# Weights of a routed FFN and a query projection prepared inside the preceding attention loop

## What was changed

The routed FFN's weights get memory of their own (`RoutedWeights`), made before the first attention. `wo_raw`, which holds wq1 and later the second attention's output weights, is also made before it. The first attention's short-lived tiles (its weights, flat q and k, xn, lnw, the staging of wk1 and wv1) are cut out of these two memories. Once they are dead, twenty pieces of 128x512 f32 (12 of wq1, 4 of wA, 4 of wB) are loaded in turn into two halves of the memory of `aT`, and GpSimd scales and splits each, two pieces after each spare piece from the third on; wR and the keys are loaded whole, before the pieces. In the routed FFN all loads, all splits and the waits for them go.

```diff
 def attention0(..., wo_raw, wq1, ffn):
...
-    FIRST, PIECE = 2, 6
+    FIRST, PIECE, PER = 2, 6, 2
...
-        wq, wk, wv = (sb(n, [P, 2, DC, w], F16) for n, w in (("wqT", L.DO), ("wkT", L.KV), ("wvT", L.KV)))
+        flats, smalls = lent(wo_raw), lent(ffn.raw)
+        wq = flats(2 * DC * L.DO).rearrange("p (s c n) -> p s c n", s=2, c=DC)
+        wk, wv = (smalls(2 * DC * L.KV).rearrange("p (s c n) -> p s c n", s=2, c=DC) for _ in range(2))
...
-        q_flat = sb("q_flat", [P, 2, L.NQ, QL], F16)
-        k_flat = sb("k_flat", [P, 2, CTX], F16)
+        q_flat = flats(2 * L.NQ * QL).rearrange("p (s m n) -> p s m n", s=2, m=L.NQ)
+        k_flat = flats(2 * CTX).rearrange("p (s n) -> p s n", s=2)
...
-        aT = sb("aT", [P, 2, CO, QL], F16)
-        xn = sb("xn", [P, TT, D], F32)
+        aT_raw = sb("aT", [P, 2 * CO * QL], F16)
+        aT = aT_raw[:, :].rearrange("p (s c q) -> p s c q", s=2, c=CO)
+        piece_in = aT_raw[:, :].bitcast(F32).rearrange("p (b n) -> p b n", b=2)
+        xn = flats(2 * TT * D).bitcast(F32).rearrange("p (t n) -> p t n", t=TT)
...
+        later = [(a["wq1"][c * P:(c + 1) * P, n:n + D], [wq1[:, s, c, n:n + D] for s in range(2)], L1.sq)
+                 for c in range(DC) for n in range(0, wq1.shape[3], D)]
+        later += [(a["wA"][c * P:(c + 1) * P, :], [ffn.wa[:, s, c, :] for s in range(2)], ffn.SW) for c in range(DC)]
+        later += [(a["wB"][c * P:(c + 1) * P, :], [ffn.wb[:, s, c, :] for s in range(2)], ffn.SW) for c in range(ffn.NBC)]
...
             sp.wait_ge(s_ones1, 16)
+            sp.dma_start(ffn.wr_in[:, :, :], by_chunk(a["wR"])).then_inc(s_keys, 16)
+            sp.dma_start(ffn.keys[:, :], a["keysT"]).then_inc(s_keys, 16)
+            for k, (src, _, _) in enumerate(later):
+                wait(sp, s_split, k - 1)
+                sp.dma_start(piece_in[:, k % 2, :], src).then_inc(s_piece[k % 2], 16)
...
+            def scaled(src, dst, scale):
+                settled(pool.tensor_scalar(dst[0], src, scale, 0.0, ALU.mult, ALU.add))
+                settled(pool.tensor_scalar(src, src, scale, 0.0, ALU.mult, ALU.add))
+                return pool.tensor_tensor(dst[1], src, dst[0], ALU.subtract)
+
+            def piece(k):
+                pool.wait_ge(s_piece[k % 2], 16 * (k // 2 + 1))
+                scaled(piece_in[:, k % 2, :], *later[k][1:]).then_inc(s_split, 1)
+                pool.wait_ge(s_split, k + 1)
...
                 ins.then_inc(s_fs, 1)
+                if f == FIRST - 1:
+                    pool.wait_ge(s_kq, 2 * NKQ)
+                    pool.wait_ge(s_red, FILLS)
+                    pool.wait_ge(s_vc, len(VCH))
+                    pool.wait_ge(s_keys, 32)
+                    settled(scaled(ffn.wr_in[:, :, :], [ffn.wr[:, s, :, :] for s in range(2)], ffn.SW))
+                if f >= FIRST:
+                    for k in range((f - FIRST) * PER, min((f - FIRST + 1) * PER, len(later))):
+                        piece(k)
             pool.wait_ge(s_fs, len(spare))
+            pool.wait_ge(s_split, len(later))
...
+def routed_ffn(nc, x_sb, ident32, w, late, tag):
...
         @block.sync
-            for n, (dst, src) in enumerate(((wr32, wR), (wa32, wA), (wb32, wB))):
-                sp.dma_start(dst[:, :, :], src.rearrange("(c p) n -> p c n", p=P)).then_inc(s_in[n], 16)
-            sp.dma_start(keys[:, :], keysT).then_inc(s_in[3], 16)
-            for c in range(DC):
-                sp.dma_start(wq1_in[:, c, :], wQ[c * P:(c + 1) * P, :]).then_inc(s_wq1[c], 16)
...
         @block.gpsimd
-            for c in range(DC - 1):
-                pool.wait_ge(s_wq1[c], 16)
-                pool.tensor_scalar(wq1[:, 0, c, :], wq1_in[:, c, :], scale1, 0.0, ALU.mult, ALU.add).then_inc(s_wq1_step, 1)
...
-                pool.tensor_tensor(wq1[:, 1, c, :], wq1_in[:, c, :], wq1[:, 0, c, :], ALU.subtract)
...
         @block.scalar
-            high(0)
...
-            high(1, halves[0])
...
-            high(1, halves[1])
...
-            high(2)
-            act.wait_ge(s_wq1[DC - 1], 16)
-            act.activation(wq1[:, 0, DC - 1, :], wq1_in[:, DC - 1, :], ACT.Copy, scale=scale1).then_inc(s_hi, 1)
...
         @block.vector
-            low(0, 1)
...
-            low(1, 2, halves[0])
...
-            low(1, 3, halves[1])
...
-            low(2, 4)
...
-            dve.wait_ge(s_hi, 5)
-            dve.scalar_tensor_tensor(wq1[:, 1, DC - 1, :], wq1_in[:, DC - 1, :], scale1, wq1[:, 0, DC - 1, :], ALU.mult,
-                                     ALU.subtract)
...
         @block.tensor
-            pe.wait_ge(s_lo, 1)
...
-            pe.wait_ge(s_in[3], 16)
...
-            pe.wait_ge(s_lo, 3)
...
-            pe.wait_ge(s_lo, 4)
```

More of the change, by code:

```diff
@@ L63, in wait, with lent, take, attention0 @@
         eng.wait_ge(sem, value)
+def lent(raw):
+    at = [0]
+    def take(n):
+        at[0] += n
+        return raw[:, at[0] - n:at[0]]
+    return take
 def chunks(n, step):
     return [(a, min(step, n - a)) for a in range(0, n, step)]
-def attention0(nc, L, x_sb, id32, id16, a, hT, wkv1, k1_raw, v1_raw, k1, v1, ones, L1, early):
+def attention0(nc, L, x_sb, id32, id16, a, hT, wkv1, k1_raw, v1_raw, k1, v1, ones, L1, early, wo_raw, wq1, ffn):
     G, R, T, CO, HD, VW = L.G, L.R, L.T, L.CO, L.HD, 32
@@ L163, in attention0 @@
         attn = sb("attn", [P, TT, L.DO], F32)
-        aT = sb("aT", [P, 2, CO, QL], F16)
-        xn = sb("xn", [P, TT, D], F32)
+        aT_raw = sb("aT", [P, 2 * CO * QL], F16)
+        aT = aT_raw[:, :].rearrange("p (s c q) -> p s c q", s=2, c=CO)
+        piece_in = aT_raw[:, :].bitcast(F32).rearrange("p (b n) -> p b n", b=2)
+        xn = flats(2 * TT * D).bitcast(F32).rearrange("p (t n) -> p t n", t=TT)
         o_sb = sb("o", [P, QL], F32)
-        lnw = sb("lnw", [P, D], F32)
-        w1_in = sb("w1_in", [P, DC * L1.KV], F32)
+        lnw = smalls(2 * D).bitcast(F32)
+        w1_in = smalls(2 * DC * L1.KV).bitcast(F32)
         pair_in = sb("pair_in", [P, 2, BANK], F32)
@@ L207, in attention0 @@
         s_f, s_fc, s_fs = sem("spare"), sem("spare_taken"), sem("spare_split")
+        s_piece, s_split, s_keys = [sem(f"piece_in{n}") for n in range(2)], sem("piece_split"), sem("ffn_keys_in")
         s_a, s_ahi, s_alo, s_y = sem("attn_turned"), sem("aT_hi"), sem("aT_lo"), sem("y")
@@ L738, in _, with __init__ @@
                         ins.then_inc(s_y, 1)
-def routed_ffn(nc, x_sb, ident32, wA, wB, wR, keysT, wQ, wq1, late, scale1, tag):
-    E, RANK, RD, SCALING = 64, 8, 16, 2.0
+class RoutedWeights:
+    E, RANK, RD, SW = 64, 8, 16, 64.0
     NB = E * RANK
     NBC = NB // P
-    SW = 64.0
-    NEG = -3.0e38
+    def __init__(self, nc, stack):
+        sb = lambda name, shape, dt: stack.enter_context(nc.sbuf_tensor(f"f0_{name}", shape, dt))
+        self.raw = sb("w", [P, 2 * DC * self.NB + 2 * self.NBC * D], F16)
+        n = 2 * DC * self.NB
+        self.wa = self.raw[:, 0:n].rearrange("p (s c n) -> p s c n", s=2, c=DC)
+        self.wb = self.raw[:, n:n + 2 * self.NBC * D].rearrange("p (s c n) -> p s c n", s=2, c=self.NBC)
+        self.wr = sb("wr", [P, 2, DC, self.RD], F16)
+        self.wr_in, self.keys = sb("wr_in", [P, DC, self.RD], F32), sb("keys", [self.RD, self.E], F32)
+def routed_ffn(nc, x_sb, ident32, w, late, tag):
+    E, RANK, RD, NBC, SW = w.E, w.RANK, w.RD, w.NBC, w.SW
+    wr, wa, wb, keys = w.wr, w.wa, w.wb, w.keys
+    SCALING, NEG = 2.0, -3.0e38
     ctx = ExitStack()
@@ L754, in routed_ffn @@
     with ctx:
[L755 to L761, removed]
         xn = sb("xn", [P, TT, D], F32)
@@ L779, in routed_ffn @@
         blocks = lambda bank: psum[:, bank, :].rearrange("p (c n) -> p c n", n=P)
[L781 to L784, removed]
         s_var, s_std, s_xn, s_xT, s_xhi, s_xlo = (sem(n) for n in ("var", "std", "xn", "xT", "xhi", "xlo"))
@@ L788, in routed_ffn @@
         block = ctx.enter_context(nc.Block())
-        pairs = ((wr32, wr), (wa32, wa), (wb32, wb))
-        halves = slice(0, DC // 2), slice(DC // 2, DC)
         late.use(psum, (2, 3))
-        @block.sync
-        def _(sp):
-            for n, (dst, src) in enumerate(((wr32, wR), (wa32, wA), (wb32, wB))):
-                sp.dma_start(dst[:, :, :], src.rearrange("(c p) n -> p c n", p=P)).then_inc(s_in[n], 16)
-            sp.dma_start(keys[:, :], keysT).then_inc(s_in[3], 16)
-            for c in range(DC):
-                sp.dma_start(wq1_in[:, c, :], wQ[c * P:(c + 1) * P, :]).then_inc(s_wq1[c], 16)
-        @block.gpsimd
-        def _(pool):
-            for c in range(DC - 1):
-                pool.wait_ge(s_wq1[c], 16)
-                pool.tensor_scalar(wq1[:, 0, c, :], wq1_in[:, c, :], scale1, 0.0, ALU.mult, ALU.add).then_inc(s_wq1_step, 1)
-                pool.wait_ge(s_wq1_step, 2 * c + 1)
-                pool.tensor_scalar(wq1_in[:, c, :], wq1_in[:, c, :], scale1, 0.0, ALU.mult, ALU.add).then_inc(s_wq1_step, 1)
-                pool.wait_ge(s_wq1_step, 2 * c + 2)
```

(11 more changed lines are left out.)

## The program it belongs to

```python
x = x + attention0(layernorm(x), ctx)        # rmsnorm * ln_w, 32 query heads of 16, 8 key heads, 1601 keys of ctx
x = x + routed(layernorm(x))
x = x + attention1(layernorm(x), ctx)        # 16 query heads of 96, 4 key heads, keys of ctx and x
x = x + int8_ffn(x)                          # rmsnorm, weights and activations rounded to 127 steps

def routed(x, A_w, B_w, Wq_w, keys):         # 64 experts of rank 8, 16 chosen
    q = einsum('bsd,rd->bsr', x, Wq_w)
    scores = einsum('bsr,er->bse', q, keys)
    top_vals, top_idx = top_k(scores, 16)
    gate = sum(one_hot(top_idx, 64) * softmax(top_vals)[..., None], axis=-2)
    z = einsum('bsd,nd->bsn', x, A_w).reshape(*, 64, 8)
    z_gated = (z * gate[..., None]).reshape(*, 512)
    return einsum('bsn,on->bso', z_gated, B_w) * 2.0
```

## Baseline

| | |
|---|---|
| median of the runs | 461.09 us |
| the profiled execution | 459.83 us |
| its span on the slowest core | 458.0 us |
| spans of the 8 cores | 447.5 to 458.0 us |
| busy: PE, DVE, ACT, POOL | 85%, 71%, 57%, 37% |

### One profiled run, no edit

One profiled execution on the slowest core, in us unless ns is written; L12 is line 12 of the kernel. 1 busy time (PEld: TensorE's weight loads), 2 busy tenths in 40 slices (PEclk: granted clock), 3 DMA queues, 4 the chain that ended last, 5 costly groups with the idle time before them and its releaser, 6 DMA issues. The chain is left out here.

```text
span 458.0 us, 7378 instructions; the slowest of 8 cores (447.5 to 458.0 us)
## 1 busy us (share of the span) xinstructions
PE 387.4 (85%) x2958; PEld 182.5 (40%) x2958; DVE 323.2 (71%) x473; ACT 259.6 (57%) x382; POOL 171.4 (37%) x154
## 2 busy tenths in 40 slices
PE   0679579999999999999996968979899989987764
PEld 0346332232333333333353436734445545542323
DVE  5957648988898788860155864978869898993354
ACT  3433226877777676777643414355687875972232
POOL 9138071211301232211303960025565765787020
PEclk9989889999999999999997999998999998998878
DMA  8977710000000000000049113001213121544000
GB/s 164 294 261 106 151 50 1 3 1 1 2 1 0 1 2 1 1 2 1 0 85 337 42 50 137 2 0 29 79 55 126 67 93 53 196 133 176 1 0 24
DMA packets 13958, 31.27 MB, mean 68 GB/s; under 512 B 1539, under 2 KB 3869, under 8 KB 13917
## 3 DMA queue, kind: packets, MB, share of 16 engines
q1 hardware_dynamic: 13923, 30.79, 23.4%
HBM read 29.17 MB, written 1.62 MB: 67 GB/s over the span
## 5 line engine op out<-in xcount | busy, mean ns | idle before, releaser
L474 DVE TENSOR_REDUCE a_mpart<-a_ps 128x2 f32<-128x1024 f32 x96 | 113.6, 1221 | 16.5 <-PE a_ps L592 15.2
L392 ACT ACTIVATE a_p<-a_ps 128x1024 f32<-128x1024 f32 (+1 forms) x104 | 104.7, 1022 | 35.6 <-PE a_ps L619 33.9
L1288 POOL TENSOR_TENSOR a_p<-a_p 128x512 f16<-128x512 f32 (+1 forms) x60 | 78.2, 1317 | 70.7 <-ACT a_p L1372 70.3
L633 PE MATMUL a_ps<-a_p,a_v 128*32 128x256 f32 (+1 forms) x832 | 66.2, 391 | 0.2 <-ACT a_p L392 0.2
L1595 PE MATMUL a_ps<-a_p,a_v 128*97 128x512 f16 (+1 forms) x180 | 51.1, 393 | 3.0 <-POOL a_p L1288 3.0
L1581 PE MATMUL a_ps<-a_q,a_k 98*128 98x512 f16 (+1 forms) x180 | 50.1, 388 | 0.8 <-ACT a_q L1352 0.8
L1426 DVE TENSOR_REDUCE a_mpart<-a_ps 128x1 f32<-128x512 f32 (+1 forms) x64 | 39.3, 637 | 15.7 <-PE a_ps L1552 15.0
L1371 ACT ACTIVATE a_p<-a_ps 128x512 f32<-128x512 f32 (+1 forms) x60 | 36.4, 607 | 20.7 <-PE a_ps L1595 19.4
L302 POOL TENSOR_SCALAR a_last_in<-a_pair_in 32x401 f32<-32x401 f32 (+1 forms) x12 | 6.3, 524 | 97.4 <-ACT a_pair_in L373 97.4
L619 PE MATMUL a_ps<-a_q,a_k 64*128 64x512 f16 (+1 forms) x208 | 40.7, 388 | 1.3 <-DVE a_mpart L474 1.0
L592 PE MATMUL a_ps<-a_k,a_q 64*128 64x512 f16 (+1 forms) x224 | 33.8, 334 | 5.9 <-ACT a_p L392 3.3
(11 more groups left out here) (239 smaller groups left out, 577.8 us busy)
## 6 DMA issues: line engine op xcount, KB each, us to landing
a_k<-in_ctxT SPq DMA_DIRECT2D x4, 800.5 KB, 14.6
f_wq_in<-in_wq SPq DMA_DIRECT2D x4, 768.0 KB, 12.8
a_stage<-in_wo SPq DMA_DIRECT2D x4, 768.0 KB, 6.0
f_raw<-in_Wd SPq DMA_DIRECT2D x4, 688.0 KB, 5.2
f_raw<-in_Wg SPq DMA_DIRECT2D x5, 512.0 KB, 3.5
f_raw<-in_Wu SPq DMA_DIRECT2D x5, 512.0 KB, 4.3
a_k<-a_k_parts SPq DMA_DIRECT2D x6, 200.1 KB, 7.4
a_v<-in_wq SPq DMA_DIRECT2D x1, 1024.0 KB, 21.2
```

Of the source, the lines that this page charges most:

```text
L392: act.activation(p_buf[0:n, e % NP, :, :], psum[0:n, bank:bank + 2, :], ACT.Exp, scale=float(HD) ** -0.5).then_inc(s_exp, 1)
L474: ins = dve.tensor_reduce(parts[:, :, m], psum[:, bank:bank + 2, 0:ln], AX, ALU.max)
L633: ins = pe.matmul(oT[row:row + VW, :], v_all[0:n, t, s * NG + g, :], p_buf[0:n, e % NP, s, r * QL:(r + 1) * QL], start=t == 0, stop=t == T ...
L1288: pool.tensor_tensor(p16[0:n, buf, 1, :], p32[0:n, buf, :], p16[0:n, buf, 0, :], ALU.subtract).then_inc(s_plo, 1)
```

## Measured

Run time went down by 2.9%.

The changed kernel took 446.84 us (median of 4 runs, 445.36 to 448.19) against 460.09 us (459.56, 460.09 and 461.09); the ratio is 0.9708, 95% interval 0.9659 to 0.9757. The profiled execution took 445.99 us. Executions in which one die's cores ran at a lower clock are left out of every time from here on (one of 476.43 us among those of the kernel before, which is still part of the median of 461.09 us at the head).

A forecast was written before the change was run, and what follows sets the result against it. Weight loads and splits, not TensorE, hold up the routed FFN; TensorE's order alone saves 8.0 us, the next stage some 1.4, 9.4 in all, with the first loop about free: 451.5 us, 80% range 448.0 to 456.5.

The forecast's parts named there:

- The lower clock inside the stage: Routed FFN: after the scores wait 3.44 us for the keys, TensorE starts z at a lower clock; no separate size given.
- The work fits in the first loop: First loop: GpSimd takes twenty pieces of some 2.5 us, 50 us together; few microseconds, if any, come back.
- The 12 us that slower maxima would have cost: First loop, strongest counter-case: GpSimd slows VectorE's maxima or delays spare pieces, a tenth of 120 us, giving 464 us.
- 8.0 us from TensorE's order: Routed FFN: with all weights ready TensorE's own order ends the stage at 263.4 us against 271.4, 8.0 us less.
- Some 1.4 us more in the next stage: Next stage's start: without the idle gap 24 value matmuls take nearer 4.2 us than 5.74, some 1.4 us more gained.
- The rest of the span put at nothing: Outside the routed FFN and the next stage's start: no gain counted, 9.4 us being the gain in all.
- the wait for the keys: Routed FFN: the router's scores wait 3.44 us for the keys, which queue behind the other loads.
- VectorE's chain: Routed FFN: top 16 and gate should fit beside the value tile and z, without VectorE splits and with GpSimd silent.

The follow-up runs named there:

- another version of it: Against the kernel with wq1 alone in the loop: wR, wA, wB and keys also loaded there, their splits left in the routed FFN; 452.61 us, one execution.

## Looking back

### Why the prediction was wrong

The forecast was 451.5 us, a gain of 9.4 to 9.6 us; measured were 446.84 us and a gain of 13.3 against the 460.09 us of the kernel before. The direction, the place and the free first loop were right; the size was not, and the time fell below the range's lower end of 448.0. One microsecond of the miss is the base: the forecast started from 461.09 us, the median of three runs of which one took 476.43.

**The main cause of the gain.** The routed FFN stage no longer waits for loads and splits of weights and has become as short as TensorE's own order of work: 27.63 us on every core instead of 35.34 to 39.15, which is 10.05 us less at the medians and 9.6 at the means. No single load or split carries it. With wq1 alone moved into the loop the stage came to 31.96 us and the kernel to 451.74; with the FFN's own weights alone moved, to 28.86 and 446.61, which cannot be told from the whole change, so moving the FFN's own weights is what the time needed. The two parts, 5.7 and 8.8 us of stage, sum to more than the whole, because they delay each other: wq1's loads queued behind those of the FFN (its first chunk landed 14 us into the stage, and 6 with the FFN's loads gone), and its splits on GpSimd and the FFN's on VectorE stood in each other's way (23.1 us for GpSimd's three chunks, and 18.8). Starting from wq1 moved, loading the FFN's weights early too makes the stage 2.2 us shorter and splitting them early another 2.1.

**The lower clock inside the stage: seen, not priced.** The forecast said that z starts at a lower clock, and its sum takes z at the 5.34 us of the full clock without saying what the lower one had cost. On the slowest core the scores, the value tile behind them and z took 1.11, 4.02 and 5.99 us against 0.65, 2.12 and 5.34 after, 3.0 us in all; over the eight cores it is 0 to 4.4, 1.9 at the median. TensorE had stood still 3.44 us before the scores. After the change the granted clock is 1.00 for the whole stage on every core. How much of this lay on the path of the stage is not shown, as z waited over 1.5 us for VectorE's split of wA on seven cores.

**"The work fits in the first loop": right.** The forecast put twenty pieces of 2.5 us on GpSimd into the first attention's loop and expected the loop to take no longer. Loop and what follows up to the FFN take 167.17 us before and after, with 20 pieces of 2.4 us. The maxima of 128x1024 from PSUM stay at 1221 ns. The 12 us that slower maxima would have cost did not come.

**"8.0 us from TensorE's order": the step that failed first.** The forecast let TensorE's own work set the stage's end and summed it to 29.6 us. That TensorE's order sets the end was right; the measured stage, 27.63 us, is 2.0 us shorter than the sum. The sum added the whole duration of each group of matmuls, with its last matmul draining, while the next group starts before that: a value tile lasts 2.11 us and the next group starts 1.95 after it (249.73 to 251.68), z 5.34 and 5.18. The transposes were taken at 1.25 us from a row with a pause in its middle; they take 1.04, 0.87 to the next start. The scores were taken at 1.11 us from a row at the lower clock; they take 0.65, 0.59 to the next start. Term by term: end of the query 8.29 for 8.44, hand-over 0.46 for 0.6, scores 0.59 for 1.11, value tiles 5.86 for 6.33, z 5.18 for 5.34, transposes 0.87 for 1.25, last product 5.34 for 5.34, end 1.04 for 1.2, which is 27.63 for 29.6. The Trainium skill (TensorE: Matmul & The Clock Gate, Single matmul latency and Back-to-back issue gap) gives one bf16 matmul of 512 columns (398 + 512) / 2.4 = 379 ns and the gap between isolated ones 512 / 2.4 + 2.5 = 216 ns, but says that in a stream of weight loads and matmuls one takes about 131 ns. The trace, in f16, agrees with the first two and not with the 131: 24 matmuls of 512 columns, each with a weight load, take 5.34 us, and 5.18 to the next group, which is 24 x 216 ns and one drain of 0.16.

**"Some 1.4 us more in the next stage": right on the core that was read, absent on most.** The forecast let the next stage's 24 value matmuls fall from 5.74 us to 4.2, which is 1.5 by its own numbers; they take 4.06. The slowest core before had 8.40 us from the second attention's start to its query product, and all have 6.72 after, 1.7 us less. But six of eight had 6.72 before as well; on the mean core it is 0.4 us.

**The rest of the span put at nothing: the second step that failed.** The forecast took the gain on the slowest core, core 7, as the gain of the kernel. On that core the stage is 10.0 us shorter and the next one 1.7, 11.7 in all. But the time is that of whichever core is slowest, and from core 7 of the profiled execution before (458.0 us) to core 4 of the one after (444.2) it is 13.8: another 1.6 us lie behind the second attention's query product (178.22 and 176.61 us) and 0.6 ahead of the FFN. The part behind the query product has the same mean over the cores before and after, 175.0 us, but differs between cores, 173.6 to 178.2 before and 172.8 to 176.7 after; why is not shown. The unequal stage lengths, 3.8 us apart before, did not single out core 7, whose 37.59 us is near the mean of 37.27.

Over more executions the slowest core lay 4.5 us above the mean of the eight before (13 executions) and 3.4 after (4), so the mean span fell by 11.1 us and the slowest by 12.3. Loads in the stage may be a reason for the greater lead, since they alone spread its length, but single executions differ by as much (1.6 to 6.1 before), and the one execution at hand of a kernel with equal stages and the splits left in them has 4.5. The mean span of the two profiled executions fell by 10.8 us: 9.6 in the stage, 0.4 in the next, and 0.7 ahead of the first loop's first exp (65.7 and 65.0 us), where the profiled executions of the other kernels lie between 64.8 and 65.6, so that it may be chance. Against the 459.79 us of the thirteen later executions of the kernel before the gain is 12.9 us, not 13.3.

**A reading that was right but not the lever.** The forecast named the wait for the keys, 3.44 us. With the keys loaded first and nothing else changed the kernel took 461.46 us, a ratio of 1.0044 to before: the scores then waited up to 3.4 us for ScalarE's copy of the query, which stands behind ScalarE's wait for wA; the stage's median fell by only 0.6 us, as GpSimd's splits still ended it; and the next stage's beginning, behind a longer idle time of TensorE, took 2.5 us more at the median. With wq1 already gone from the stage the same edit again gave nothing, 452.46 us against 451.74.

**GpSimd against VectorE.** The forecast counted on VectorE's chain to fit once GpSimd was silent; it did: the gate is ready 13.5 us into the stage, when the first half of z comes at 14.1. VectorE's mask product and gate, whose two operands both lie in SBUF, took 1.38 and 2.52 us beside GpSimd and 0.29 and 0.29 without. With wq1 alone left in the stage they took 1.39 and 2.51 again, a subtraction ahead of them 2.06 instead of 0.29, and the stage was 1.2 us longer than with wq1 moved too. The Trainium skill (SBUF — State Buffer, Who interferes with whom) says that a VectorE instruction with two SBUF inputs contends with a GpSimd instruction that reads SBUF, that a reduction never does on this chip, and that the shared ports are an exclusive lock. By that rule the maxima of the first loop go free and the gate does not, and the trace agrees: 1222 and 1221 ns for the maxima, but 2.52 us for the gate against 0.29 with GpSimd silent. The slow mask product and gate each ended 0.15 us after the GpSimd instruction that ran beside them.

### What to carry to other kernels

Work that is moved should go where the engine that takes it is idle and where its neighbour's instructions read PSUM or one operand; here 48 us of GpSimd's splits in a loop of maxima cost nothing, while its splits of wq1 in a stage of two-operand VectorE work cost that stage 1.2 us when they (18.8 us) were all that was left in it, and 5.7 (23.1 us) with their loads behind those of the FFN. Do not add up waits that share one queue or one pair of engines: take each part away alone, and look which engine ends the stage then, and what stands behind the wait that you removed. When a stretch will run without waits, sum it from start to start of the groups at the full clock. The slowest core sets the time, and which core that is can change, so look at the rest of its span too.

### What the runs showed of the hardware

- VectorE and GpSimd slow each other in both directions when VectorE has two SBUF operands: VectorE's 128x2048 split of wB takes 2.29 us alone and 3.45 to 5.12 beside GpSimd, GpSimd's 128x1536 scaling 1.47 alone and 3.39 beside VectorE. VectorE's mask product and gate ended 0.15 us after the GpSimd instruction beside them.
- An idle TensorE lost its clock between stages in some executions and cores and not in others: after 3.47 us of idling the 24 matmuls took 5.74 us on core 7 of the kernel before, after 3.46 us 4.06 on its core 4, which is their length at the full clock; with the keys loaded first they took 6.48 after 5.03 us. The granted clock was 0.66 on core 7 before and 0.50 with the keys first in the five microseconds from 272 us, mixtures of the 2.4 and the 1.2 GHz level.
- With no load to wait for, the eight cores ran the stage in the same 27.63 us, and another version of it in 29.76 to 29.78.
